# Placing routed tokens three tiles at a time into a region per expert, with rows scattered as two fp16 halves

**Trace summary.** How to read it: one execution, slowest core, us unless ns; L and a number is a source line. 1 busy time by engine, 2 the same in 40 slices (tenths; PEclk the granted TensorE clock), 3 DMA queues, 4 the chain that set the end, 5 groups by cost and what they waited for, 6 DMA issues and landing times. The chain is left out here.

```text
span 2091.7 us, 48283 instructions
## 1 busy us (share of the span) xinstructions
PE 1730.2 (83%) x17458; PEld 1301.7 (62%) x17475; DVE 1217.5 (58%) x2456; ACT 1021.6 (49%) x1525; POOL 527.7 (25%) x549
## 2 busy tenths in 40 slices
PE   7999946899998650089999999999349999996597
PEld 6888833566655450078888888888335566663255
DVE  4888855778877324033333333333467777764897
ACT  5777733666664223033333333333226666653697
POOL 3333322222221007700000000000253434310486
PEclk9999977999999655589999999999769999997799
DMA  8500041111110107311110011100432222211011
GB/s 271 179 2 2 1 144 31 30 28 35 29 33 20 46 0 244 117 32 36 35 30 30 30 39 32 30 30 26 126 101 61 72 72 59 71 40 46 25 37 39
DMA packets 113474, 120.77 MB, mean 58 GB/s; under 512 B 15761, under 2 KB 101281, under 8 KB 113057
## 3 DMA queue, kind: packets, MB, share of 16 engines
q1 hardware_dynamic: 107040, 101.71, 15.5%
q0 software_dynamic: 6272, 16.85, 2.6%
HBM read 56.03 MB, written 31.53 MB: 42 GB/s over the span
## 5 line engine op out<-in xcount | busy, mean ns | idle before, releaser
L1737 DVE TENSOR_REDUCE at_MX<-at_BANKS 128x4 f32<-128x1024 f32 (+1 forms) x224 | 267.5, 1219 | 104.4 <-PE at_BANKS L1315 104.4
L2314 DVE SCALAR_TENSOR_TENSOR moe_XN<-moe_P,moe_XN 128x512 f32<-128x512 f32 x144 | 99.6, 692 | 360.1 <-PE moe_P L2178 360.1
L1091 ACT ACTIVATE at_PT<-at_BANKS 128x1024 f32<-128x1024 f32 (+1 forms) x256 | 227.1, 916 | 165.6 <-PE at_BANKS L1348 162.8
L2094 ACT ACTIVATE moe_XN<-moe_P 128x512 f32<-128x512 f32 x144 | 86.0, 597 | 325.0 <-PE moe_P L2178 325.0
L2191 PE MATMUL moe_PY<-moe_W2H,moe_XN 128*128 x1152 | 200.3, 273 | 2.3 <-DVE moe_XN L2318 2.3
L2178 PE MATMUL moe_P<-moe_XN,moe_W1H 128*128 128x256 f16 x1152 | 197.7, 274 | 3.2 <-DVE moe_XN L2307 1.5
L2178 PE MATMUL moe_P<-moe_XN,moe_W3H 128*128 128x256 f16 x1152 | 197.2, 273 | 0.0
L2178 PE MATMUL moe_P<-moe_XN,moe_W1L 128*128 128x256 f16 x576 | 157.7, 274 | 0.0
L2178 PE MATMUL moe_P<-moe_XN,moe_W3L 128*128 128x256 f16 x576 | 157.4, 273 | 0.0
L2191 PE MATMUL moe_PY<-moe_W2L,moe_XN 128*128 x576 | 157.1, 273 | 0.0
L892 POOL DMA_INDIRECT at_YG<-moe_ys,SLOTI x2 | 1.7, 853 | 602.1 <-POOLq L66 601.8
(11 more groups left out here) (388 smaller groups left out, 4221.0 us busy)
## 6 DMA issues: line engine op xcount, KB each, us to landing
tok_X<-in_x SPq DMA_DIRECT2D x48, 256.0 KB, 3.7
moe_RAW<-in_w SPq DMA_DIRECT2D x12, 1024.0 KB, 6.1
moe_xs<-tok_ZERO SPq DMA_DIRECT2D x36, 256.0 KB, 2.5
moe_XG<-moe_xs SPq DMA_DIRECT2D x36, 256.0 KB, 2.7
moe_ys<-moe_YB SPq DMA_DIRECT2D x36, 256.0 KB, 2.2
at_KBA<-at_ZK SPq DMA_DIRECT2D x2, 4096.0 KB, 18.2
at_QS<-at_RH SPq DMA_DIRECT2D x128, 32.0 KB
at_QS<-at_RH SPq DMA_DIRECT2D x64, 64.0 KB
```

The lines of the kernel that those rows point to most:

```text
L1091: nc.scalar.activation(PT[:, p % 4, :, 0:w_], slots.at(f"T{p}")[:, :, 0:w_], ACT.Exp, scale=SCALE).then_inc(pt, 1)
L1737: nc.vector.tensor_reduce(out, src, AX.X, ALU.max).then_inc(mx, 1)
L2094: nc.scalar.activation(SG[:, fp % 2], P13[:, fp % 2], ACT.Silu, scale=1.0 / WS).then_inc(sg, 1)
L2314: nc.vector.scalar_tensor_tensor(out=GF[:, fp % 2], in0=P13[:, 2 + fp % 2], scalar=1.0 / WS, in1=SG[:, fp % 2], op0=ALU.mult, op1=ALU.mult ...
```

**Old kernel.**

| | before |
|---|---|
| median of 3 runs | 2089.93 us (2089.92 to 2093.03) |
| the profiled execution's own time | 2093.6 us |
| its span | 2091.7 us |
| mean granted TensorE clock | 0.908 of full speed |
| PE busy | 1730.2 us (83%) |
| VectorE (DVE) busy | 1217.5 us (58%) |
| ScalarE (ACT) busy | 1021.6 us (49%) |
| GpSimd (POOL) busy | 527.7 us (25%) |

**Computes.**

```python
def _L0_ffn_ref(x, router_w, router_b, w1, w3, w2):
    import jax, jax.numpy as jnp
    import numpy as np
    B, S, D, F, E, K = (4, 512, 256, 1024, 4, 2)
    b, s, d = x.shape
    T = b * s
    e = router_w.shape[1]
    xf = x.reshape(T, d)
    logits = xf @ router_w + router_b
    probs = jax.nn.softmax(logits, axis=-1)
    top_p, top_i = jax.lax.top_k(probs, K)
    top_p = top_p / jnp.sum(top_p, axis=-1, keepdims=True)
    gates = jnp.zeros((T, e), xf.dtype).at[jnp.arange(T)[:, None], top_i].add(top_p)
    h = jax.nn.silu(jnp.einsum('td,edf->etf', xf, w1)) * jnp.einsum('td,edf->etf', xf, w3)
    expert_out = jnp.einsum('etf,efd->etd', h, w2)
    out = jnp.einsum('te,etd->td', gates, expert_out)
    return out.reshape(b, s, d)

h = _L0_tok_ref(x, L0_tok_learnable_weights)
h = jnp.concatenate([jnp.broadcast_to(cls_tok, (h.shape[0], 1, h.shape[2])), h], axis=1)
h = h + _L0_attn_ref(_layernorm(h, axis=-1), L0_attn_Wq, L0_attn_Wk, L0_attn_Wv, L0_attn_Wo)
h = h + _L0_ffn_ref(_layernorm(h, axis=-1), L0_ffn_router_w, L0_ffn_router_b, L0_ffn_w1, L0_ffn_w3, L0_ffn_w2)
h = h + _L1_attn_ref(_layernorm(h, axis=-1), L1_attn_W_kqv, L1_attn_b_kqv, L1_attn_W_proj, L1_attn_b_proj, L1_attn_slopes)
h = h + _L1_ffn_ref(_layernorm(h, axis=-1), L1_ffn_w_gate, L1_ffn_w_up, L1_ffn_w_down)
return h
```

**Modification.** The expert stage works group by group (three tiles) up to the scatter. Each expert gets a region of its own, 17 blocks long, in `moe_xs`, so a row's place no longer hangs on the counts of all experts: `choose` finds the two experts of each token of a group, `rank` sums up the ranks on TensorE from the masks of this group and of those before it, `place` forms the row numbers, and GpSimd scatters the group. The weight splits are put between the groups. After the last group the table of blocks holds for each block its expert and its first row; the loads of the block loop read that row from the table, and the row numbers in the packed `moe_ys` are found by subtracting each region's gap. The rows go out as 256 high and 256 low fp16 values, split before the scatter (`HALF`) with ScalarE and VectorE, and a block is turned by eight fp16 transposes where four fp32 ones stood; one ScalarE copy then keeps both halves, and VectorE's subtraction per block is gone. The softmax over four becomes one exponential of the difference of the two chosen logits. The tokenizer zeroes 68 blocks of `moe_xs` where it zeroed 36. The number of blocks that are run stays 36.

```diff
-        ZERO = s.sb("ZERO", [P, 2, D], F32)
+        ZERO = s.sb("ZERO", [P, 2, 2 * D], F16)
...
-            with sp.Fori(0, NBLK) as j:
+            with sp.Fori(0, ROWS // BS) as j:
                 sp.dma_start(XS[bass.ds(j * BS, BS), :].rearrange("(c p) d -> p c d", p=P), ZERO[:]).then_inc(rows_zero, 16)
-            sp.wait_ge(rows_zero, 16 * NBLK)
+            sp.wait_ge(rows_zero, 16 * (ROWS // BS))
...
-ROWS = NBLK * BS
-BIG = 1.0e6
+REG = 17 * BS
+ROWS = E4 * REG
...
+        XN = s.sb("XN", [P, 3, GT, D], F32)
+        HALF = s.sb("HALF", [P, NT, 2, D], F16)
...
+        XT = flat[:, 12288:14336].rearrange("p (a h k t) -> p a h k t", a=2, h=2, k=2)
+        XTH, XTL = XT[:, :, 0], XT[:, :, 1]
+        IDH = s.sb("IDH", [P, P], F16)
...
+        PT = s.ps("PT", [P, 2, 2, BS], F16)
...
+        R = PY[0][:, 0:NT * E4].rearrange("p (n e) -> p n e", e=E4)
+        RL = (PT[:].rearrange("p h k t -> p (h k t)").bitcast(F32), PR_)
...
+            sp.wait_ge(table, 1)
             sp.wait_ge(scattered, 16 * NSCAT)
 
+            def first(j):
+                return sp.value_load(TAB[0:1, 1, bass.ds(j, 1)], min_val=0, max_val=ROWS - BS)
+
             def load(j, par):
-                sp.dma_start(XG[:, par], rows(XS, j * BS)).then_inc(xg[par], 16)
+                sp.dma_start(XG[:, par], rows(XS, first(j))).then_inc(xg[par], 16)
...
-            pool.wait_ge(slots, 1)
-            pool.wait_ge(norm, GRPS)
             for i in range(NT):
+                if i % GT == 0:
+                    pool.wait_ge(low_rows, i // GT + 1)
+                    pool.wait_ge(slots, i // GT + 1)
                 n = B if i == CLS else P
                 for a in range(2):
-                    pool.indirect_dma_start(out=XS[:, :], out_offset=bass.IndirectOffsetOnAxis(ap=SLOTI[0:n, a, i:i + 1], axis=0),
-                                            in_=XN[0:n, i, :], in_offset=None).then_inc(scattered, 16)
+                    pool.indirect_dma_start(out=XS[:, :], out_offset=bass.IndirectOffsetOnAxis(ap=SLOTX[0:n, a, i:i + 1], axis=0),
+                                            in_=HALF[0:n, i].rearrange("p h d -> p (h d)"), in_offset=None).then_inc(scattered, 16)
...
-            run_steps(act, keep, GRPS)
-            act.wait_ge(gated, 2)
-            nc.scalar.activation(PR[:], PR[:], ACT.Exp).then_inc(rex, 1)
-            for m in range(NM):
+
+            def high_weights(m):
                 act.wait_ge(raw_in[m % 2], 16 * (m // 2 + 1))
                 nc.scalar.activation(halves(m)[0], RAW[:, m % 2], ACT.Copy, scale=WS).then_inc(wh, 1)
 
-            def x_high(j, par):
+            ahead = {3: (0,), 4: (1,), 5: (2,), 6: (3,), 7: (4, 5), 8: (6,), 9: (7,), 10: range(8, NM)}
+            for g in range(GRPS):
+                act.wait_ge(norm, g + 1)
+                nc.scalar.activation(HALF[:, tiles(g), 0], XN[:, g % 3], ACT.Copy).then_inc(high_rows, 1)
+                keep(g, g % 2, False)
+                for m in ahead.get(g, ()):
+                    high_weights(m)
+            act.wait_ge(apart, 1)
+            nc.scalar.activation(EX[:], DD[:], ACT.Exp).then_inc(rex, 1)
+
+            def x_halves(j, par):
                 act.wait_ge(xt, j + 1)
-                nc.scalar.activation(XTH[:, par], PT[:], ACT.Copy).then_inc(xh, 1)
+                nc.scalar.activation(XT[:, par], PT[:], ACT.Copy).then_inc(xh, 1)
...
+                        mm = nc.tensor.matmul(RL[par][:, t * E4:(t + 1) * E4], XTF[:, par, k, t * P:(t + 1) * P], RW[:, k], start=(k == 0), stop=(k == 1), skip_group_check=True)
...
+            def rank(g):
+                a, b = g * GT, (g + 1) * GT
+                pe.wait_ge(chosen, g + 1)
+                nc.tensor.matmul(R[:, a:b], SQ[:, 0], M[:, a:b], start=True, stop=False, skip_group_check=True)
+                nc.tensor.matmul(R[:, a:b], SQ[:, 1], EREG[:].rearrange("p (n e) -> p n e", n=1).broadcast_to([P, GT, E4]), start=False, stop=(g == 0), skip_group_check=True)
+                for t in range(b - 1):
+                    at = max(a, t + 1)
+                    mm = nc.tensor.matmul(R[:, at:b], SQ[:, 1], M[:, t:t + 1].broadcast_to([P, b - at, E4]), start=False, stop=(t == b - 2), skip_group_check=True)
+                mm.then_inc(ranked, 1)
+                for t in range(a, b):
+                    mm = nc.tensor.matmul(PY[1][:, 0:E4], SQ[:, 1], M[:, t], start=(t == 0), stop=(t == NT - 1), skip_group_check=True)
+                if b == NT:
+                    mm.then_inc(counted, 1)
+
+            pe.wait_ge(sq16, 4)
+            logits(0, 0, False)
+            for n in range(1, GRPS):
                 logits(n, n % 2, False)
-            pe.wait_ge(ranked, 1)
-            pe.wait_ge(sq16, 1)
-            for a in range(2):
-                mm = nc.tensor.matmul(PR_[:, 256 + a * E4:256 + (a + 1) * E4], SQ[:, a], TOT16[:], start=(a == 0), stop=(a == 1), skip_group_check=True)
-            mm.then_inc(ranked, 1)
+                rank(n - 1)
+            rank(GRPS - 1)
...
-                for c in range(2):
-                    for k in range(2):
-                        mm = nc.tensor.transpose(PT[:, k, c * P:(c + 1) * P], XG[:, par, c, k * P:(k + 1) * P], ID[:])
+                    pe.wait_ge(xh, j)
+                for c, h, k in itertools.product(range(2), repeat=3):
+                    mm = nc.tensor.transpose(PT[:, h, k, c * P:(c + 1) * P], XG[:, par, c, h * D + k * P:h * D + (k + 1) * P], IDH[:])
...
+            def normalise(g):
+                if g >= 3:
+                    dve.wait_ge(turned, g - 2)
+                for i in range(g * GT, (g + 1) * GT):
+                    ins = nc.vector.tensor_scalar(XN[:, g % 3, i % GT], H[:, i, :], st.MEAN[:, i:i + 1], st.RSTD[:, i:i + 1], ALU.subtract, ALU.mult)
                 ins.then_inc(norm, 1)
+
+            normalise(0)
             dve.wait_ge(c_in, 16 * 5)
-            nc.vector.memset(SUMS[:, :, 0:32], 0.0).then_inc(sq16, 1)
             nc.vector.tensor_copy(SQ[:], SQF[:]).then_inc(sq16, 1)
-            dve.wait_ge(rl, CR + GRPS)
+            nc.vector.tensor_copy(EREG[:], REGION).then_inc(sq16, 1)
+            nc.vector.memset(OFF[:, 0], 0.0).then_inc(sq16, 1)
+            nc.vector.tensor_copy(IDH[:], ID[:]).then_inc(sq16, 1)
+            normalise(1)
...
+            def low_half(g):
+                dve.wait_ge(high_rows, g + 1)
+                nc.vector.tensor_tensor(HALF[:, tiles(g), 1], XN[:, g % 3], HALF[:, tiles(g), 0], ALU.subtract).then_inc(low_rows, 1)
+
+            low_half(0)
...
+            def choose(g):
+                now = tiles(g)
+                lg = LG[:, now]
+                dve.wait_ge(rl, CR + g + 1)
+                link(nc.vector.tensor_tensor(lg, RL[g % 2][:, 0:GT * E4].rearrange("p (n e) -> p n e", e=E4), each(RB[:]), ALU.add))
+                link(nc.vector.tensor_tensor(LESS[:, 0], lg.rearrange("p n (j i) -> p n j i", j=1).broadcast_to([P, GT, E4, E4]),
+                                             lg.rearrange("p n (j i) -> p n j i", i=1).broadcast_to([P, GT, E4, E4]), ALU.subtract))
+                link(nc.vector.tensor_tensor(LESS[:, 1], LESS[:, 0], TIE, ALU.is_ge))
+                link(nc.vector.tensor_reduce(RK[:, now], LESS[:, 1], AX.X, ALU.add))
+                nc.vector.scalar_tensor_tensor(out=M[:, now], in0=RK[:, now], scalar=1.5, in1=VALID[:, now].rearrange("p (n e) -> p n e", e=1).broadcast_to([P, GT, E4]), op0=ALU.is_lt, op1=ALU.mult).then_inc(chosen, 1)
+                for a in range(2):
+                    nc.vector.tensor_scalar(SEL[:, a, now], RK[:, now], float(a), None, ALU.is_equal).then_inc(step_done, 1)
+                count[0] += 2
+
+            def place(g):
+                now = tiles(g)
+                dve.wait_ge(step_done, count[0])
+                dve.wait_ge(ranked, g + 1)
+                for a in range(2):
+                    nc.vector.tensor_tensor(PICK[:, a], R[:, now], SEL[:, a, now], ALU.mult).then_inc(step_done, 1)
+                count[0] += 2
+                dve.wait_ge(step_done, count[0])
+                link(nc.vector.tensor_reduce(SLOT[:, :, now], PICK[:], AX.X, ALU.add))
+                nc.vector.tensor_copy(SLOTX[:, :, now], SLOT[:, :, now]).then_inc(slots, 1)
+
...
-            def x_low(j, par):
-                dve.wait_ge(xh, j + 1)
-                nc.vector.tensor_tensor(XTL[:, par], PT[:], XTH[:, par], ALU.subtract).then_inc(xl, 1)
+            splits = {1: (0,), 2: (1,), 3: (2,), 4: (3,), 5: (4, 5), 6: (6,), 7: (7,), 8: (8,), 9: (9, 10)}
+            for g in range(GRPS):
+                choose(g)
+                if g + 2 < GRPS:
+                    normalise(g + 2)
+                place(g)
+                if g + 1 < GRPS:
+                    low_half(g + 1)
+                for m in splits.get(g, ()):
+                    split(m)
+
+            dve.wait_ge(counted, 1)
...
+            for e in range(E4 - 1):
```

(185 more changed lines are left out.)

**Effect.** Run time went down by 3.2%.

The changed kernel takes 2023.82 us (median; 2022.71 to 2028.44), the kernel before in the same comparison 2091.48 us: a ratio of 0.9678, 95% interval 0.9656 to 0.9699. The profiled execution took 2022.71 us with a span of 2020.8 us.

What follows compares the result with a forecast made beforehand. The prediction took the expert stage's lead-in, not its loop, as the bound: 2090 us less 52 for the earlier first turn and 4 for the loop gives 2034 us, range 2013 to 2057.

Steps and rivals of the forecast that it cites:

- the bound and the mechanism: Expert stage: its lead-in binds, not its loop; scatters start after three tiles, so the first block turn comes 52 us earlier.
- the loop: Block loop: eight fp16 turns replace four fp32 ones, worth 0.1 us a block, 4 us; the loop otherwise stays as it is.
- The 725: Expert stage: first scatter at about 725 us, after one group's turn, logits, choice, rank and place from 712.
- the length of the train: GpSimd's 66 row scatters: 1.6 us each, 106 us, ending near 831 us before 6 us are added.
- hand-overs between the engines: Lead-in: 6 us added because the GpSimd and VectorE chains feed each other, putting the last scatter at about 837 us.
- the rank matmuls: Router on TensorE: 242 rank matmuls at 0.18 us, 43 us at most, fit between the other work.
- the first load: From last scatter to first block turn: 5 us as before, so the first turn at about 842 us.
- The way in which it was said that the kernel could end slower: Lead-in: engines in series at 17 us a group, last scatter near 905, time about 2102 us; chance of slower 0.04.

**Why the time fell by 3.2%, and where the prediction was off.**

**Main cause.** The loop over blocks of routed rows can begin only when GpSimd's 66 row scatters have landed, and the change starts them 62 us earlier in the stage: 16.7 us after its beginning, where it was 78.8. They run beside the router and the weight splits instead of behind the router. When the scatters were made to wait again until all groups had their row numbers, with all else of the change kept, the first one went 102.8 us into the stage and the kernel took 2096.9 us, 0.28% above the kernel before (interval 0.13% to 0.42%): the overlap that the early start gives is the whole gain.

**Right: the bound and the mechanism.** The prediction said that the lead-in of the expert stage, up to the first turn of a block, counts and the loop does not, and that scatters would begin about 725 us. They begin 16.7 us into the stage, which is 725.0 where the stage starts at 708.3, as it did before; in the profiled execution it started at 704.0. The 725 was given without a price for each of its parts, so that it fits this closely is in part luck.

**Mis-sized: the length of the train.** The 66 scatters were put at 106 us, 1.6 us each, and hand-overs between the engines at 6 us: 112. From first to last start they took 98.6. There are no hand-overs: after the first scatter GpSimd waits for no row number, so VectorE and TensorE stay ahead. And 1.6 us, close to the average of the train before (102.0 us for 66), mixed two things. A scatter that nothing holds up takes 1.27 us from start to start, 65 of them 82.6 us. Nearly all of the other 16.0 us falls on 12 scatters, one for each weight split on VectorE: they last 15.5 us longer than the usual 0.97 us in all. With the low halves of the weights left out, and so without these splits, the train took 85.4 us. What a split costs depends on when a scatter meets it, 0.9 to 2.1 us here, 1.3 on average; before, the same 12 splits cost 19.1 us, 1.6 each. That is where the 3.4 us come from by which the train became shorter.

**Wrong: the loop.** The prediction gave the fp16 turns of the blocks 0.1 us a block, 4 us in all. The turns run for 555.8 us, before 555.9: eight fp16 transposes hold TensorE as long (0.45 us) as four fp32 ones did (0.44). VectorE's freed time, 17 us in 400, lies off the path, as TensorE is busy for 399 of 400 us. With fp32 rows put back the kernel took 2025.8 us, and the changed kernel beside it 2026.6. Half of the change has no effect on the time that these runs can measure.

**Mis-sized, without effect: the rank matmuls.** The 242 small matmuls that sum up the ranks, at 0.18 us each, were put at 43 us at most, from the mean duration of one. In a run they overlap: 187 of them kept TensorE busy for 6.5 us in all. Just ahead of the last row numbers the changed kernel's timeline has 32 of them in 0.99 us, 0.03 us each:

```profile
804.82 0.99 PE L2185 MATMUL moe_PY<-moe_M,moe_SQ 128*128 128x12 f16 x32
```

**Missed, small: the first load.** From the last scatter to the first turn it takes 5.9 us where the prediction kept the 5 us of the kernel before. The load is issued 3.1 us after the last scatter's start, before 2.0; it is as long with fp32 rows, so the fp16 layout is not the reason. The block's first row now has to be read from the table first; that this costs the 1 us was not tried alone.

The misses point both ways: 13 us more out of the train than forecast, 4 us in the loop that did not come, 1 us lost at the first load. So that 2034 us lies within 10 us of the measured 2023.8 is in part luck.

The sum from rows is 64.6 us out of the stage. The rest of the measured 67.7 us is within what the unchanged stages vary between executions (start of the stage 701.0 to 708.3 us). The way in which it was said that the kernel could end slower, TensorE, VectorE and GpSimd handing over in series at 17 us a group, did not come: the row numbers of the 11 groups are ready from 719.6 to 806.4 us, 8.7 us a group.

**What to carry to other kernels.**

When a stage waits for a train of row scatters, ask first when the first one can start: a place that hangs on totals over all tokens forces the train behind the whole routing, and a region of fixed size per expert takes that away. Then size the train by the gap between undisturbed scatters, plus a price for each VectorE instruction of the kind below that meets one (a weight split of 2.29 us cost 0.9 to 2.1 us, by when the scatter met it), not by an average over a mixed stretch. An engine that does less in a loop that another engine fills gave nothing here.

**What was not expected of the hardware.**

A scatter that meets a weight split on VectorE does not slow down in proportion: it ends a fixed time after the split. The timeline of the changed kernel (start, length, engine, instruction, idle before):

```profile
736.90 0.97 POOL L2092 DMA_INDIRECT moe_xs<-moe_HALF,moe_SLOTX  x1 [0.30 <-issue]
737.14 2.29 DVE L2324 SCALAR_TENSOR_TENSOR moe_W3L<-moe_RAW,moe_W3H 128x2048 f16<-128x2048 f32 x1 [2.85 <-ACT moe_W3H L2106]
738.18 2.10 POOL L2092 DMA_INDIRECT moe_xs<-moe_HALF,moe_SLOTX  x1 [0.30 <-issue]
...
740.58 0.97 POOL L2092 DMA_INDIRECT moe_xs<-moe_HALF,moe_SLOTX  x1 [0.30 <-issue]
...
797.92 2.29 DVE L2324 SCALAR_TENSOR_TENSOR moe_W1L<-moe_RAW,moe_W1H 128x2048 f16<-128x2048 f32 x1
798.01 3.04 POOL L2092 DMA_INDIRECT moe_xs<-moe_HALF,moe_SLOTX  x1 [0.30 <-issue]
```

The scatter that began 0.24 us ahead of the split keeps its 0.97 us. The next one lasts 2.10 us and ends at 740.28, 0.85 us after the split's end at 739.43. The one at 798.01, which began 0.09 us behind its split, lasts 3.04 us, and so ends 0.84 us after it. All 12 scatters that begin while a split runs in this trace, and the 12 in that of the kernel before, end 0.84 or 0.85 us after it. The subtraction that makes a group's low rows does the same, here in the run that leaves out the low halves of the weights:

```profile
759.62 0.95 DVE L2286 TENSOR_TENSOR moe_HALF<-moe_XN,moe_HALF 128x768 f16<-128x768 f32 x1
759.96 1.46 POOL L2094 DMA_INDIRECT moe_xs<-moe_HALF,moe_SLOTX  x1 [0.30 <-DVE moe_SLOTX L2321]
```

The scatter ends at 761.42, again 0.85 us after the subtraction's end at 760.57. Both VectorE instructions read two operands from SBUF. The Trainium skill, "SBUF — State Buffer", section "Who interferes with whom", says that such an instruction contends with a GpSimd instruction that reads SBUF, and that the ports they share are an exclusive lock. For a scatter that begins while the VectorE instruction runs, these rows agree. They do not show the other direction: the split that began 0.24 us into a scatter took 2.29 us, and the splits with no scatter beside them, in the run whose scatters wait for all groups, took 2.28 to 2.29 us. The same section infers that a tensor_tensor leaves the making of DMA descriptors alone; a scatter whose row numbers lie in SBUF is held up by it all the same, 1.46 us here in place of 0.97. Which part of the scatter's work is held up, no run here shows.
